# A language-model tower in chunks of 64: another order of the parts on all five engines

## The edit

Only the table ORDER changes; no part is added, removed or changed. On VectorE l_norm and l_sum move against x_exp, c_u and c_p, and h_ex now follows x_dec0. On GpSimd c_qd stands right behind l_st and the c_bd parts follow the masks. On ScalarE h_dec moves ahead of c_hoT and x_dec0, and the h_qbd parts move to the end. On SyncE c_gw1 goes ahead of c_dr, and l_store from before f_gs to behind f_gates.

```diff
             "pe": order(
-                "x_exp0 x_exp1 t_y0 x_exp2 x_exp3 c_us0 x_sec0 x_exp4 x_exp5 t_y1 x_exp6 x_sec1 x_sec2 x_exp7 x_exp8 "
-                "c_us1 x_exp9 x_exp10 c_int0 c_head0 c_head1 c_head2 c_head3 c_head4 c_head5 x_sec3 c_head6 c_head7 "
...
+                "x_exp0 x_exp1 t_y0 x_exp2 x_exp3 c_us0 x_sec0 x_sec1 x_exp4 x_exp5 t_y1 x_exp6 x_exp7 c_us1 x_exp8 "
+                "x_exp9 x_sec2 c_int0 c_head0 c_head1 x_sec3 c_head2 x_exp10 x_exp11 c_us2 c_head3 c_head4 c_head5 "
...
             "dve": order(
-                "x_exp0 x_exp1 l_st c_u0 c_u1 x_exp2 x_exp3 x_exp4 l_norm x_exp5 x_exp6 c_p0 x_exp7 x_exp8 c_u2 c_p1 "
-                "c_u3 l_sum x_exp9 x_exp10 t_y0 t_y1 c_u4 c_p2 c_u5 t_st c_u6 x_exp11 t_xn c_p3 x_exp12 t_xnT0 t_xnT1 "
-                "x_exp13 h_eT c_den h_proj0 h_proj1 c_hm x_exp14 x_exp15 h_proj2 f_s2c h_st h_proj3 x_out f_top "
-                "f_gate h_fi h_q f_gT h_F c_norm h_m h_dcin h_G h_ex x_dec0 c_hoT0 x_dec1 c_hoT1"),
+                "x_exp0 x_exp1 l_st x_exp2 x_exp3 c_u0 l_norm c_p0 x_exp4 x_exp5 c_u1 x_exp6 x_exp7 c_p1 c_u2 c_u3 "
+                "x_exp8 x_exp9 l_sum t_y0 x_exp10 x_exp11 c_u4 t_y1 c_u5 c_p2 t_st c_u6 c_p3 t_xn x_exp12 x_exp13 "
+                "h_eT t_xnT0 t_xnT1 h_proj0 h_proj1 c_den x_exp14 c_hm h_proj2 x_exp15 f_s2c h_st h_proj3 x_out f_top "
+                "f_gate h_fi f_gT c_norm h_F h_q h_m h_dcin h_G x_dec0 h_ex x_dec1 c_hoT0 c_hoT1"),
             "act": order(
...
-                "f_enc2 f_enc3 h_proj1 h_proj2 h_proj3 f_route x_out x_c2s0 f_top x_c2s1 x_c2s2 x_c2s3 h_gates h_qbd0 "
-                "h_og h_k h_qbd1 h_qbd2 c_hoT0 h_dc c_hoT1 x_dec0 h_dec h_ex h_qbd3 x_dec1 h_sg"),
...
+                "f_enc2 f_enc3 h_proj1 h_proj2 h_proj3 f_route x_out x_c2s0 f_top x_c2s1 x_c2s2 x_c2s3 h_gates h_og "
+                "h_k h_dec h_dc c_hoT0 c_hoT1 x_dec0 h_ex h_qbd0 x_dec1 h_qbd1 h_sg h_qbd2 h_qbd3"),
             "pool": order(
-                "c_mask0 l_st c_bd1 c_mask1 c_qd c_bd2 l_gain c_mask2 c_mask3 c_bd3 c_bd4 c_bd5 c_bd6 t_st c_bd7 "
-                "g_rows c_norm h_st h_vh h_wv"),
+                "c_mask0 l_st c_qd c_mask1 c_bd1 l_gain c_mask2 c_mask3 c_bd2 c_bd3 c_bd4 c_bd5 c_bd6 t_st c_bd7 h_st "
+                "c_norm g_rows h_vh h_wv"),
             "sync": order(
-                "c_gw0 c_dr c_gw1 l_store f_gs f_gates h_gd h_dw"),
+                "c_gw0 c_gw1 c_dr f_gs f_gates l_store h_gd h_dw"),
```

More of the change, by code:

```diff
@@ L285, in tower @@
             "pe": order(
[6 rows of a table removed]
-                "x_sec7 f_logit h_q x_c2s0 x_c2s1 x_c2s2 x_c2s3 f_gT h_gates x_dec0 h_carry h_k c_hoT h_back x_dec1 "
-                "h_ex h_sg"),
[6 rows of a table added]
+                "f_route x_sec7 f_logit h_q x_c2s0 x_c2s1 x_c2s2 x_c2s3 f_gT h_gates x_dec0 c_hoT h_carry h_k h_back "
+                "x_dec1 h_ex h_sg"),
             "dve": order(
[3 rows of a table removed]
-                "f_gate h_fi h_q f_gT h_F c_norm h_m h_dcin h_G h_ex x_dec0 c_hoT0 x_dec1 c_hoT1"),
[3 rows of a table added]
+                "f_gate h_fi f_gT c_norm h_F h_q h_m h_dcin h_G x_dec0 h_ex x_dec1 c_hoT0 c_hoT1"),
             "act": order(
[3 rows of a table removed]
[3 rows of a table added]
             "pool": order(
-                "c_mask0 l_st c_bd1 c_mask1 c_qd c_bd2 l_gain c_mask2 c_mask3 c_bd3 c_bd4 c_bd5 c_bd6 t_st c_bd7 "
-                "g_rows c_norm h_st h_vh h_wv"),
+                "c_mask0 l_st c_qd c_mask1 c_bd1 l_gain c_mask2 c_mask3 c_bd2 c_bd3 c_bd4 c_bd5 c_bd6 t_st c_bd7 h_st "
+                "c_norm g_rows h_vh h_wv"),
             "sync": order(
-                "c_gw0 c_dr c_gw1 l_store f_gs f_gates h_gd h_dw"),
+                "c_gw0 c_gw1 c_dr f_gs f_gates l_store h_gd h_dw"),
         }
```

## What the kernel has to compute

```python
# x: 32 x 512 token ids
h = emb[hash_ids(x)] @ proj.T * scale            # (32, 512, 256)
h = h + mlstm(layernorm(h))                      # 8 heads; gates, a recurrent state, output gate
h = h + ffn(layernorm(h))
# ffn: sigmoid encoder -> cont (64 wide) -> top-2 gates of 8 experts,
#   expert: relu(cont @ We1 + be1) @ We2 + be2, summed by gate
#   decoded = sigmoid(sigmoid(moe @ c2s_W + c2s_b) @ dec_W + dec_b), then a layernorm
```

## Baseline

| | before |
|---|---|
| profiled execution, time | 2339.31 us |
| its span | 2337.5 us |
| granted clock of TensorE, mean | 0.953 |
| busy: TensorE matmul | 2099.5 us (90%) |
| busy: VectorE | 1725.3 us (74%) |
| busy: ScalarE | 956.9 us (41%) |
| busy: GpSimd | 1046.8 us (45%) |
| l_norm, one operation of 128x256 (L1038), two steps around 1095:1231 | 1097 ns |
| c_norm, the same form on hm (L906), same stretch | 395 ns |

### Profiler output for the unedited kernel

How to read it: one execution, slowest core, us unless ns; L and a number is a source line. 1 busy time by engine, 2 the same in 40 slices (tenths; PEclk the granted TensorE clock), 3 DMA queues, 4 the chain that set the end, 5 groups by cost and what they waited for, 6 DMA issues and landing times.

```text
span 2337.5 us, 46633 instructions
## 1 busy us (share of the span) xinstructions
PE 2099.5 (90%) x14243; PEld 1394.1 (60%) x14243; DVE 1725.3 (74%) x4723; ACT 956.9 (41%) x2561; POOL 1046.8 (45%) x1166
## 2 busy tenths in 40 slices
PE   3579999999999999999999999999999999999986
PEld 2456656665665666566666666566666656665553
DVE  3456777777777778778777777877787887777754
ACT  0344444443344444344444434444434444443321
POOL 2443554445454434545444545543454554344311
PEclk8579999999999999999999999999999999999998
DMA  3112222211222221122222122222112222211211
GB/s 94 33 33 69 78 76 72 74 55 38 78 78 74 69 70 60 42 79 77 75 69 66 41 65 79 76 70 75 56 43 73 79 75 68 78 53 35 73 49 52
DMA packets 66524, 151.68 MB, mean 65 GB/s; under 512 B 12136, under 2 KB 46704, under 8 KB 62064
## 3 DMA queue, kind: packets, MB, share of 16 engines
q1 hardware_dynamic: 62192, 140.23, 18.9%
q0 software_dynamic: 4096, 8.40, 1.4%
HBM read 122.38 MB, written 26.21 MB: 64 GB/s over the span
## 4 chain that ended last, share of the span: by engine, by line
PE 61%; DVE 16%; issue 8%; DMA 5%; SPq 4%; ACT 2%; POOL 2%; DVEq 0%; POOLq 0%; ACTq 0%
PE Y L1267 9%; PE Y L1283 6%; PE X L269 6%; PE X L271 5%; PE X L270 5%; PE X L1227 5%; PE Y L1255 5%; DMA W<-gd 4%; PE X L1186 4%; DVE z L1038 3%; PE Y L1256 3%; SPq L370 3%; PE X L1176 3%; PE X L1167 2%; PE X L1161 2%
## 5 line engine op out<-in xcount | busy, mean ns | idle before, releaser
L1008 DVE SCALAR_TENSOR_TENSOR hid<-Y,be1n,gb 128x512 f32<-128x512 f32 x512 | 367.0, 744 | 123.2 <-PE Y L1256 110.7
L608 ACT ACTIVATE W<-W,acol 128x64 f32<-128x64 f32 x1024 | 258.0, 335 | 431.3 <-POOL W L494 431.3
L1267 PE MATMUL Y<-hid,we 128*64 128x512 f32 x1024 | 290.6, 649 | 91.3 <-DVE hid L1008 91.3
L1255 PE MATMUL Y<-conth,we 128*128 128x512 f32 x512 | 251.9, 492 | 20.2 <-issue 14.7
L494 POOL TENSOR_TENSOR W<-W,future 128x512 f32<-128x512 f32 x128 | 167.5, 1320 | 156.5 <-DMA W<-gd 156.5
L1283 PE MATMUL Y<-decw,hid 128*128 128x256 f32 x1024 | 234.5, 382 | 1.5 <-ACT hid L651 1.5
L507 POOL TENSOR_TENSOR cbd<-cst,blockmask 128x264 f32<-128x264 f32 x224 | 192.2, 863 | 58.5 <-PE X L1176 29.1
L1256 PE MATMUL Y<-contl,we 128*128 128x512 f32 x512 | 212.8, 416 | 0.0
L1283 PEld LDWEIGHTS Y<-decw,hid 128*128 128x128 f32 x1024 | 189.6, 190 | 26.7 <-ACT hid L651 2.5
L1186 PEld LDWEIGHTS X<-vh,W 128*64 128x64 f32 x4096 | 161.8, 142 | 73.1 <-issue 53.8
L1255 PEld LDWEIGHTS Y<-conth,we 128*128 128x128 f32 x512 | 103.4, 202 | 141.6 <-DVE hid L1008 70.4
(11 more groups left out here) (239 smaller groups left out, 4815.8 us busy)
## 6 DMA issues: line engine op xcount, KB each, us to landing
gb<-gs SPq DMA_DIRECT2D x32, 2048.0 KB, 7.1
W<-gd SPq DMA_DIRECT2D x128, 256.0 KB, 3.9
out<-z SPq DMA_DIRECT2D x32, 512.0 KB, 3.0
gdec<-dec SPq DMA_DIRECT2D x128, 64.0 KB
decT<-gdec SPq DMA_DIRECT2D x32, 256.0 KB, 3.1
e<-in_emb,idxs POOLq DMA_INDIRECT x128
W<-in_we SPq DMA_DIRECT2D x2, 512.0 KB
gb<-in_wall SPq DMA_DIRECT2D x1, 784.0 KB
```

What stands on the lines that cost most here:

```text
L608: ins = act.activation(W[:, c, h * L:(h + 1) * L], W[:, c, h * L:(h + 1) * L], ACT.Exp, bias=acol[:, c, h:h + 1], scale=-1.0)
L1008: dve.scalar_tensor_tensor(out=hid[:, ch % 4, :], in0=Y[ch % 2][:], scalar=be1n[:, ch:ch + 1], in1=gb[:, ch // 2, :], op0=ALU.max, op1=ALU ...
L1255: mm(Y[ch % 2][:], w, conth[:], start=True, stop=False)
L1267: mm(Y[2][x:x + M, :], we2[:, ch, :], hid[:, ch % 4, :], start=ch == 1, stop=j == NCH // 2 - 1).then_inc(w2_t.sem, 1)
```

## Measured

The edit cost 6.8% of the run time.

The changed kernel takes 2495.1 us (median of 4 runs, 2489.3 to 2509.0) against 2336.8 us before (2334.0 to 2341.3): ratio 1.0684, 95% interval 1.0635 to 1.0733. It is slower, 158 us or 4.9 us in each of 32 steps. The direction was the forecast one; the time lies above the range.

What follows compares the result with a forecast made beforehand. TensorE, busy in all but some 5 us of each 68 us step, was taken as the bound; 1.3 us for l_norm's later end plus about 1.1 us made 2.4 us in 32 steps, 77 us more: 2414 us, range 2330 to 2470.

Steps and rivals of the forecast that it cites:

- this mechanism: SyncE's queue serves in order, so the z store behind gb lands about 1.8 us after gb; x_dec0 must wait.
- a 16 KB write: gd, issued at 1138.68 during broadcast gb, needed 3.5 us and landed with it at 1142.2; read as in-order service.
- the sum: Per step: 1.3 us from l_norm's later end plus about 1.1 us for c_p0, 2.4 us in each of 32 steps.
- what l_norm gains: On VectorE, l_norm falls from 4.16 to 1.6 us because GpSimd's c_qd waits for a transfer beside it.
- one part now ahead of x_exp4: c_p0, which the new order puts ahead of x_exp4: about 1.1 us more a step.
- x_dec0 4.3 us later: On VectorE x_dec0 moves from 1139.40 to 1143.7, since it may not overwrite z before the store lands.
- the end of l_norm: On VectorE l_norm ends at 1158.1 instead of 1156.8, 1.3 us later, despite taking only 1.6 us.
- the wait of c_qd on GpSimd: GpSimd goes from l_st to c_qd, which waits for a transfer, so l_norm should run nearly undisturbed.
- 2273 us if the store were not in the way: Store lands before VectorE reaches x_dec0; hid's 2.49 us wait mostly vanishes, 2 us a step; faster had chance 0.22.
- the other orders' gain: TensorE's 2.49 us wait for hid mostly vanishes with a shorter l_norm: 2 us a step, if the store isn't late.

## Looking back

### Why the kernel became slower, and why the predicted size was wrong

**The main cause: the store of z issued behind the gate broadcast.** The change moved l_store on SyncE's queue from ahead of f_gs to behind f_gates. The 512 KB store then lands 9.4 us after its issue instead of 3.0, because the 2 MB broadcast gb is ahead of it, and VectorE may not write the next z (x_dec0) before. VectorE stood 181.4 us in front of x_dec0, in 30 waits of 6.0 us on average, and TensorE 139.3 us behind it for ex, which h_ex on VectorE computes behind x_dec0 in the new order and TensorE transposes. That move alone, in the kernel before, took it from 2336.8 to 2492.5 us; taken back alone in the changed kernel it gave 2330.9 instead of 2495.1. The late issue isn't the point: with the store issued behind the write of gT, but in front of gb, the kernel took 2333.3 us and the store landed in 3.0 us. The prediction had named this mechanism, from a 16 KB write that was issued in the middle of the broadcast and landed with it, and it was right. The Trainium skill's page "DMA: Bandwidth & Descriptors" says under "Queues, rings and completion order" that each DMA engine takes a ring's descriptors in order, though a later one may finish its write first; the trace agrees in that the store, issued some 0.6 us behind gb, landed 9.4 us after its issue, and gb 8.5 us after its own (medians).

**The step that failed: the sum was drawn up and closed at l_norm.** The prediction followed the delay from the store through x_dec0, dec and the gather of W to the end of l_norm on VectorE, took off what l_norm gains, added 1.1 us for one part now ahead of x_exp4, and took what was left, 2.4 us a step, as what TensorE loses there, waiting for hid (VectorE's result for an expert chunk): 77 us in all. Measured were 4.9 us a step and 158 us. Two things are wrong with that sum.

- *The path.* The delays themselves were close: x_dec0 4.3 us later by the prediction and 4.7 us in the trace, the end of l_norm 1.3 and 1.8 us, counted from the issue of gb. But TensorE had stopped before it came to hid: it waited 139.3 us in all for ex, and its first x_exp started 6.0 us later, so l_norm's end was no longer late for it, and a shorter l_norm could give nothing of that back. Its waits for hid did not grow; they fell from 94.9 to 69.8 us. With the store alone moved, in the kernel before, those waits stayed (91.6 us), TensorE waited 135.1 us for x_dec0 itself, and the kernel lost 156 us all the same.
- *The term that was left out.* The other move on SyncE's queue, c_gw1 ahead of c_dr, is not in the sum at all, and the wait of c_qd on GpSimd stands there as a gain only. c_gw1, the second half of the gather of W, waits for the first half, so c_dr loads decT later, and GpSimd, which now has c_qd straight behind l_st, waits 3.0 us for decT in the step read (109.3 us in all). c_mask1, l_gain and, on VectorE, c_p1 and l_sum come behind. Counted from gb's issue l_sum started 6.4 us later than before, when l_norm had ended only 1.8 us later. With c_dr alone put back the changed kernel took 2433.1 us, 62 us less, and TensorE's waits for hid fell to 40.3 us; with the store early as well, the same exchange is worth 45 us (2330.9 to 2286.1).

**How the 81 us that were missing divide.** The prediction gave 2273 us if the store were not in the way, and 2414 with it: by that the late store costs 141 us. The runs put it at 147 to 164 us. That this is near is partly luck, since the path was another. Without the late store the kernel took 2330.9 us and not 2273, and 45 of these 58 us are the exchange of c_gw1 and c_dr; the new orders of the four other engines are worth some 51 us (2336.8 to 2286.1), where the prediction had 64, 2 us a step. So, counted in this order, the store was priced 23 us too low, the exchange was left out at 45, and the other orders' gain was taken 13 us too high.

**l_norm's gain was the other face of GpSimd's wait.** The prediction held that l_norm falls to 1.6 us because GpSimd idles beside it. It fell to 1.38 us, over the whole kernel 408 ns an operation in place of 1026. But GpSimd idles there only while c_qd waits. With c_dr back in front l_norm goes up to 938 ns an operation, and the kernel is 62 us faster. The quiet was dearer than the noise. The Trainium skill's page "SBUF — State Buffer", under "SBUF: two separate sides", describes one port pair that VectorE, in an operation that runs in a two-port mode or has two inputs in SBUF, shares with GpSimd: whichever starts first holds it for the whole instruction, and the other waits. The trace agrees as far as 408 against 1026 ns for the same operation shows it; in which mode l_norm runs, no run here shows.

**The clock takes a share of the store's price.** The prediction counted only the delay. Behind TensorE's wait of 4.2 us for ex in the step read, the granted clock falls from 1.00 to 0.50 (2.4 to 1.2 GHz): the second matmul of x_exp0 then takes 0.63 us instead of 0.39, and the first t_y 2.58 us instead of 1.89. The mean granted clock is 0.922 over the changed kernel, 0.953 over the kernel before, and 0.962 with the store put back. The profile's busy times give an estimate of how the price divides. Between the run with the store alone put back and the changed kernel the span grows by 169.6 us; TensorE's busy time, for the same 14243 matmuls, grows by 66.0 us of that (2080.8 to 2146.8), and the time in which it isn't busy by the other 103.6. For the store moved alone in the kernel before, they are 47.7 and 117.8 us of 165.5. How much of the longer busy time is the clock and how much are waits inside a matmul no run separates.

**What the new orders win by themselves.** Of the 51 us that the four other engines' orders win with SyncE's order as before, TensorE's waits for hid account for 20.6 (94.9 to 74.3 us) and those for the routing result g for 16.5 (18.0 to 1.5 us). The small VectorE operations ahead of g became faster (481 to 195 ns for the first comparison); h_vh, which ran on GpSimd beside them, comes later now. That its absence is the reason was not tested, and the rest of the 51 us was not taken apart.

### What to carry to other kernels

A store that frees a single buffer is part of the next producer's chain: look which transfers stand ahead of it on its queue, by bytes, before it is moved, and issue it ahead of the big ones. When an operation gets faster because its neighbour idles, ask why the neighbour idles and what stands behind that neighbour; here the idle engine's wait cost more than the fast operation gave. And follow a delay past the first place where it is made up, to the last part that hangs on it in the same step.

### What the runs showed of the hardware that was not expected

A transfer that is issued later on the queue can lengthen the one ahead of it. With the store alone moved behind gb, gb's own landing went from 7.1 to 8.4 us; in the changed kernel, where the store is issued 0.6 us behind gb, it was 8.5 us, and with the store in front of gb 9.0 us. And a stop of TensorE of 4.4 us or so in each step (139.3 us in 31 waits for ex), behind which the clock fell to 0.50 in the step read, went with a fall of the mean granted clock from 0.962 to 0.922. A shorter gap, 1.43 us ahead of the first x_exp in one step with the store alone put back, had no such fall behind it: the clock was 1.00 in every stretch read there.
